# Embedding tower on one core: four passes over the hot tables instead of two

## What was changed

Each pass now covers one chunk, so there are four. One group of ones holds one row of four tables of equal size for that chunk; 24 tables are hot and 15 are gathered, which makes 52 lookups a pass, 208 in all. Tables are loaded four at a time (a quad, each table by two DMAs), and split in halves of a quad. The outer products of chunks 0, 1 and 2 are laid beside the lookups of later chunks, that of chunk 3 comes last. Two accumulators take turns, and the hidden layer gets PSUM of its own. The gathered rows have six slots, not eight. ScalarE's program follows the same order of turns.

```diff
-GATHER_SLOTS = 8
+GATHER_SLOTS = 6
 ROWS_P = 125
+SPRAY_P = 112


 SMALL_J, MID_J = 8, 10
-N_SMALL, N_MID = 17, 8
+N_SMALL, N_MID = 16, 8
 N_HOT = N_SMALL + N_MID
-J = [SMALL_J] * N_SMALL + [MID_J] * N_MID
-TWO = 2
-START = [sum(J[:n]) // TWO for n in range(N_HOT)]
-GROUPS = sum(J) // TWO
-PASSES = 2
-PASS_CHUNKS = CHUNKS // PASSES
-WIDTH = PASS_CHUNKS * CB
-VISITS = PASSES * N_HOT
+QUAD = 4
+QUADS = N_HOT // QUAD
+QUAD_J = [SMALL_J] * (N_SMALL // QUAD) + [MID_J] * (N_MID // QUAD)
+HALF = 2
+UNIT_J = [j // HALF for j in QUAD_J for _ in range(HALF)]
+UNITS = len(UNIT_J)
+UNIT_START = [sum(UNIT_J[:u]) for u in range(UNITS)]
+GROUPS = sum(UNIT_J)
+LOOKUPS = CHUNKS * GROUPS


 ONEHOTS = 5
 NARROWS = 3
-HALVES = 4
-STAGES = 3
-IDS_ROWS = 3
+HALVES = 3
+STAGES = 2
+IDS_ROWS = 2
...
-SUM_AT = (1, 50)
+SUM_AT = (72, 120, 168)
...
-COLD_SUMS_AT = {30 + 3 * u: CHUNK_TILES + u for u in range(CHUNK_TILES)}
-COLD_SUMS_AT.update({88 + 4 * u: 2 * CHUNK_TILES + u for u in range(CHUNK_TILES)})
+COLD_SUMS_AT = {20: 0, 38: 1, 56: 2, 70: 3, 86: 4, 98: 5, 110: 6, 118: 7, 130: 8, 142: 9, 154: 10, 166: 11}
+LAST_SUM_AT = LOOKUPS + 2
+TURNS = SUM_AT[-1] + OUTPUT_AFTER + 3
...
-        stage = sb("stage", [P, STAGES, MID_J * EMB], fp32)
-        halves = sb("halves", [P, HALVES, MID_J, 2 * EMB], fp32r)
-        onehot = sb("onehot", [P, ONEHOTS, TWO * WIDTH], fp32r)
-        narrow = sb("narrow", [P, NARROWS, TWO * WIDTH], bf16)
+        stage = sb("stage", [P, STAGES, QUAD, MID_J * EMB], fp32)
+        halves = sb("halves", [P, HALVES, QUAD, MID_J // HALF, 2 * EMB], fp32r)
+        onehot = sb("onehot", [P, ONEHOTS, QUAD * CB], fp32r)
+        narrow = sb("narrow", [P, NARROWS, QUAD * CB], bf16)
...
-        acc_ps = ps("acc_ps", [P, CHUNKS, CB])
+        y_sb = sb("y_sb", [1, CB], fp32)
+        acc_ps = ps("acc_ps", [P, 2, CB])
+        h_ps = ps("h_ps", [P, 2, CB])
...
+            def load_tables(q):
+                if q >= STAGES:
+                    sp.wait_ge(low_ready, (q - STAGES + 1) * HALF)
+                j = QUAD_J[q % QUADS]
+                for t in range(QUAD):
+                    rows = tables[hot[q % QUADS * QUAD + t]].rearrange("(p j) e -> p (j e)", j=j)
+                    for part in (slice(0, SPRAY_P), slice(SPRAY_P, ROWS_P)):
+                        sp.dma_start(stage[part, q % STAGES, t, 0:j * EMB], rows[part, :])\
+                            .then_inc(table_landed[q % STAGES], 16)
...
+            def high(w):
+                q = w // HALF
+                act.wait_ge(table_landed[q % STAGES], (q // STAGES + 1) * 16 * QUAD * 2)
+                if w >= HALVES:
+                    act.wait_ge(hot_free, groups_before(w - HALVES + 1))
+                rows, hi, _ = rows_of(w)
                 nc.scalar.activation(hi, rows, ACT.Copy).then_inc(high_ready, 1)
...
+            for x in range(TURNS):
+                if x < LOOKUPS:
+                    build(x)
+                    w = UNIT_OF[x]
+                    if x - groups_before(w) == UNIT_J[w % UNITS] - 2 and w + 1 < CHUNKS * UNITS:
+                        low(w + 1)
+                if x == 0:
+                    store_ids()
+                elif x == GROUPS:
+                    split_dense_weights()
+                elif x == SUM_AT[0] - 2:
                     dve.wait_ge(const_landed, 16 * 3)
-                if N_HOT - 1 - CHUNK_TILES <= v < N_HOT - 1:
-                    sum_tile(v - (N_HOT - 1 - CHUNK_TILES))
-                if v == N_HOT - 2:
-                    split_dense_weights()
-            for c in range(PASS_CHUNKS, CHUNKS):
-                if c > PASS_CHUNKS:
+                    nc.vector.tensor_copy(turn_r[:, :], turn_sb).then_inc(turns_ready, 1)
+                    place_dense_weights()
+                    dve.wait_ge(w1d_copied, 1)
+                    dve.wait_ge(pair_w_landed, 16 * 2 * PAIR_LOADS)
+                    last_weights()
+                for c in range(CHUNKS - 1):
+                    if x - SUM_AT[c] == ROTATE_AFTER - 1:
+                        sum_parts(c)
+                    k = step_at(c, x)
+                    if k is not None:
+                        product(c, k)
+                if x in COLD_SUMS_AT:
+                    sum_tile(COLD_SUMS_AT[x])
+                if x == LAST_SUM_AT:
                     for u in range(CHUNK_TILES):
-                        sum_tile(c * CHUNK_TILES + u)
-                sum_parts(c)
-                for k in range(STEPS):
-                    product(c, k)
+                        sum_tile((CHUNKS - 1) * CHUNK_TILES + u)
+            sum_parts(CHUNKS - 1)
+            for k in range(STEPS):
+                product(CHUNKS - 1, k)
...
-                for i in range(TWO):
-                    for a in range(PASS_CHUNKS):
-                        at = i * WIDTH + a * CB
-                        last = nc.tensor.matmul(acc_ps[:, v // N_HOT * PASS_CHUNKS + a, :],
-                                                halves[0:ROWS_P, v % HALVES, g * TWO + i, :],
-                                                onehot[0:ROWS_P, x % ONEHOTS, at:at + CB],
-                                                start=v % N_HOT == 0 and g == 0 and i == 0, stop=False,
-                                                skip_group_check=True)
+                for t in range(QUAD):
+                    last = nc.tensor.matmul(acc_ps[:, x // GROUPS % 2, :], halves[0:ROWS_P, w % HALVES, t, g, :],
+                                            onehot[0:ROWS_P, x % ONEHOTS, t * CB:(t + 1) * CB],
+                                            start=x % GROUPS == 0 and t == 0, stop=False, skip_group_check=True)
                 last.then_inc(hot_free, 1)
...
-            for c in range(PASS_CHUNKS, CHUNKS):
-                add_cold(c)
-                if c > PASS_CHUNKS:
-                    hidden2(c - 1, 0)
-                fold(c)
-                if c > PASS_CHUNKS:
-                    hidden2(c - 1, 1)
-                rotate_first(c)
-                if c > PASS_CHUNKS:
-                    output(c - 1)
-                for k in range(STEPS):
-                    outer_step(c, k)
-                hidden1(c)
-            hidden2(CHUNKS - 1, 0)
-            hidden2(CHUNKS - 1, 1)
-            output(CHUNKS - 1)
+            for x in range(TURNS):
+                if x < LOOKUPS:
+                    look_up(x)
+                if x == LAST_SUM_AT:
+                    add_cold(CHUNKS - 1)
...
+            c = CHUNKS - 1
+            fold(c)
+            rotate_first(c)
+            for k in range(STEPS):
+                outer_step(c, k)
+            hidden1(c)
+            hidden2(c, 0)
+            hidden2(c, 1)
+            output(c)
```

More of the change, by code:

```diff
@@ L112, in tower @@
         wb = late[:, :].rearrange("p (k o) -> p k o", k=PAIR_TILES + 1)
-        ids_first = late[:, 0:WIDTH].bitcast(i32)
+        ids_first = late[:, 0:QUAD * CB].bitcast(i32)
+        ids_raw = late[:, QUAD * CB:QUAD * CB + FLAT].bitcast(i32)
+        ids_h = late[:, QUAD * CB + FLAT:QUAD * CB + FLAT + FLAT // 2].bitcast(fp16)
         z_sb = late[:, 0:2 * CB].rearrange("p (m b) -> p m b", m=2)
@@ L143, in tower @@
         index_landed = [sem(f"index_landed{i}") for i in range(3)]
-        first_landed = sem("first_landed")
+        first_landed = [sem(f"first_landed{i}") for i in range(HALF)]
         first_cast = sem("first_cast")
@@ L189, in tower, with groups_before @@
         y_copied = sem("y_copied")
-        out_landed = [sem(f"out_landed{i}") for i in range(2)]
+        out_landed = sem("out_landed")
         block = ctx.enter_context(nc.Block())
-        def groups_before(v):
-            return v // N_HOT * GROUPS + START[v % N_HOT]
+        def groups_before(w):
+            return w // UNITS * GROUPS + UNIT_START[w % UNITS]
         def directs_before(x):
@@ L201, in narrows_before, with step_at @@
             return x // 2
-        def step_at(c, y):
-            k, off = divmod(y - SUM_AT[c] - STEP_AFTER, STRIDE)
+        def step_at(c, x):
+            k, off = divmod(x - SUM_AT[c] - STEP_AFTER, STRIDE)
             return k if off == 0 and 0 <= k < STEPS else None
+        BEGINS = {groups_before(w): w for w in range(CHUNKS * UNITS)}
+        UNIT_OF = [w for w in range(CHUNKS * UNITS) for _ in range(UNIT_J[w % UNITS])]
         @block.sync
@@ L210, in _, with load_ids @@
             ids_tiles = ids.rearrange("(t p) f -> p t f", p=P)
[L212 to L223, removed]
+            def load_tables(q):
[7 more added lines that the diff above has]
+                            .then_inc(table_landed[q % STAGES], 16)
+            def load_ids(q):
+                if q >= IDS_ROWS:
+                    last = groups_before((q - IDS_ROWS + 1) * HALF)
                     sp.wait_ge(direct_ready, directs_before(last))
                     sp.wait_ge(narrow_ready, narrows_before(last))
[L226 to L230, removed]
+                sp.dma_start(ids_bc[:, q % IDS_ROWS, :].rearrange("p (a b) -> p a b", a=QUAD),
```

(204 more changed lines are left out.)

71 lines of the change are left out of this document (34 added, 37 removed).

## The computation

```python
f_sigma = jnp.sum(inputs, axis=1)                      # e: (2048, 39, 64) -> (2048, 64)
p = (f_sigma[:, :, None] * f_sigma[:, None, :]).reshape(B, E * E)
z = p @ p_weight                                       # (4096, 256)
h = jnp.concatenate([z, dense_ctx], axis=1)            # 256 + 16
h = jnp.maximum(h @ W_top1 + b_top1, 0.0)              # 512
h = jnp.maximum(h @ W_top2 + b_top2, 0.0)              # 256
y = h @ W_top3                                         # 1
```

## Baseline

| What | Value |
|---|---|
| Time, median of 3 runs | 484.5 us (483.94 to 486.92) |
| The profiled execution: time, span | 484.62 us, 482.8 us |
| Busy: TensorE, VectorE, ScalarE, GpSimd | 432.0, 332.7, 259.9, 298.7 us |
| VectorE, ScalarE and TensorE from 60 to 120 us | 53.57, 51.05, 49.84 us of 60 |
| TensorE in lookups, 864 matmuls | 233.6 us |
| Gathers: 224, first and last issued at | 2.8 and 368.3 us |
| Sum of the gathered rows of one tile | 1.725 us, 16 times |
| Longest wait for a table's DMA on the chain | 11.46 us, from 106.21 us on |
| Store of the ids to memory, and first load of ids from there | 8.66 us from 4.83 us on, then 4.32 us |

### Profiler output for the unedited kernel

One profiled execution on the slowest core, in us unless ns is written; L12 is line 12 of the kernel. 1 busy time (PEld: TensorE's weight loads), 2 busy tenths in 40 slices (PEclk: granted clock), 3 DMA queues, 4 the chain that ended last, 5 costly groups with the idle time before them and its releaser, 6 DMA issues.

```text
span 482.8 us, 4211 instructions
## 1 busy us (share of the span) xinstructions
PE 432.0 (89%) x1396; PEld 256.8 (53%) x1396; DVE 332.7 (69%) x402; ACT 259.9 (54%) x203; POOL 298.7 (62%) x228
## 2 busy tenths in 40 slices
PE   0898888878877999999999899999997899999998
PEld 0565555555556656666455566665445444444432
DVE  3788888899999899999633897789334434433310
ACT  2687888888777755655538575646436000320022
POOL 6788888888888888888777787778774000000000
PEclk9999999999997999999999999999999899999999
DMA  5776777867544843534522553442110000000000
GB/s 157 212 236 210 237 223 214 247 212 201 176 127 142 223 133 117 156 116 122 138 70 81 139 151 97 118 131 83 23 25 14 12 0 1 0 0 0 1 0 0
DMA packets 37698, 54.89 MB, mean 114 GB/s; under 512 B 8942, under 2 KB 14574, under 8 KB 37676
## 3 DMA queue, kind: packets, MB, share of 16 engines
q1 hardware_dynamic: 30500, 47.25, 32.0%
q0 software_dynamic: 7168, 7.35, 7.3%
q10 hardware_dynamic: 8, 0.01, 0.0%
HBM read 54.25 MB, written 0.21 MB: 113 GB/s over the span
## 4 chain that ended last, share of the span: by engine, by line
PE 59%; DVE 15%; ACT 11%; issue 9%; DMA 5%; SPq 1%; ACTq 0%
PE z_ps L664 21%; PE acc_ps L575 19%; ACT onehot L334 9%; PE z_ps L631 6%; DVE narrow L442 5%; DVE onehot L442 4%; PE z_ps L623 3%; PE rot_ps L623 3%; PE rot_ps L599 3%; DVE cold_sum L449 2%; DMA stage<-in_tbl 2%; DMA ids_rows<-ids_h 2%; DVE halves L429 1%; ACT halves L328 1%; PE acc_ps L639 1%
## 5 line engine op out<-in xcount | busy, mean ns | idle before, releaser
L309 POOL DMA_INDIRECT gathered<-in_tbl,index x224 | 298.5, 1333 | 70.3 <-issue 68.0
L575 PE MATMUL acc_ps<-onehot,halves 125*128 125x512 f32 x864 | 233.6, 415 | 44.7 <-ACT onehot L334 32.7
L334 ACT ACTIVATE onehot<-narrow 125x2048 fp32r<-125x2048 bf16 x108 | 206.1, 1913 | 87.6 <-DVE narrow L442 86.2
L575 PEld LDWEIGHTS acc_ps<-onehot,halves 125*128 125x128 f32 x864 | 162.3, 194 | 115.7 <-ACT onehot L334 51.2
L442 DVE TENSOR_SCALAR onehot<-ids_bc,row_sb 125x2048 fp32r<-125x2048 f16 x108 | 139.1, 1288 | 4.7 <-DMA ids_bc<-ids_rows 3.5
L664 PE MATMUL z_ps<-prod,wa 128*128 128x512 f32 x256 | 122.0, 599 | 0.6 <-DVE prod L509 0.6
L509 DVE TENSOR_TENSOR prod<-rot_ps,s_rep 128x512 f32<-128x512 f32 x68 | 46.6, 688 | 52.5 <-PE rot_ps L599 52.5
L442 DVE TENSOR_SCALAR narrow<-ids_bc,row_sb 125x2048 bf16<-125x2048 f16 x108 | 80.8, 749 | 0.1
L664 PEld LDWEIGHTS z_ps<-prod,wa 128*128 128x128 f32 x256 | 48.6, 191 | 44.4 <-issue 38.7
L429 DVE TENSOR_TENSOR halves<-stage,halves 125x512 fp32r<-125x512 f32 (+1 forms) x50 | 36.5, 731 | 47.5 <-ACT halves L328 47.1
L599 PE MATMUL rot_ps<-s_parts,turn_r 128*128 128x512 f32 x68 | 51.3, 765 | 1.9 <-DVE s_parts L496 1.9
(11 more groups left out here) (39 smaller groups left out, 79.4 us busy)
## 6 DMA issues: line engine op xcount, KB each, us to landing
ids_bc<-ids_rows SPq DMA_DIRECT2D x49, 512.0 KB, 5.3
stage<-in_tbl SPq DMA_DIRECT2D x34, 250.0 KB
stage<-in_tbl SPq DMA_DIRECT2D x16, 312.5 KB
gathered<-in_tbl,index POOLq DMA_INDIRECT x224, 4.2
wa<-in_pair_a SPq DMA_DIRECT2D x17, 128.0 KB, 4.0
late<-in_pair_b SPq DMA_DIRECT2D x17, 128.0 KB, 7.7
w_sb<-in_W_top SPq DMA_DIRECT2D x2, 512.0 KB, 5.6
late<-in_ids_hot SPq DMA_DIRECT2D x1, 512.0 KB, 6.0
```

Source lines behind the costliest of these rows:

```text
L309: nc.gpsimd.indirect_dma_start(out=gathered[:, slot, g, :], out_offset=None, in_=tables[f], in_offset=bass.IndirectOffsetOnAxis(ap=index[: ...
L334: nc.scalar.activation(onehot[0:ROWS_P, x % ONEHOTS, :], narrow[0:ROWS_P, x // 2 % NARROWS, :], ACT.Copy)\
L575: last = nc.tensor.matmul(acc_ps[:, v // N_HOT * PASS_CHUNKS + a, :], halves[0:ROWS_P, v % HALVES, g * TWO + i, :], onehot[0:ROWS_P, x % O ...
```

## Timing with the edit

New time over old: 1.012, so slower.

The changed kernel takes 490.48 us (median of 4 runs, 489.56 to 491.88), the kernel before 484.22 us beside it (4 runs). The ratio is 1.012 (95% interval 1.007 to 1.017): slower by 1.2%. The profiled execution took 491.01 us, with a span of 489.2 us.

A forecast was written before the change was run, and what follows sets the result against it. VectorE was taken to bound the first pass, TensorE later: first outer product near 135 us, its end near 203, two rounds to 403, some 7 us of waiting, then 71.8 and about 3 more, giving 485 us, range 468 to 500.

The forecast's parts named there:

- the course up to the join: From start to chunk 2's hidden layers: first outer product near 135 us, its end near 203, two rounds to 403.
- some 7 us of waiting for sums: Behind 403 us, TensorE waits some 7 us for the last four sums, as the add precedes chunk 2's hidden layers.
- the outer product taken from the end is paid for earlier: Whole kernel: the shorter tail is paid for by a slower start and only 80 lookups, not 108, without outer products.
- the end: From chunk 2's hidden layers to the end: 71.8 us as before, and about 3 more.
- the late copy of the last sum: Behind chunk 2's hidden layers: the last sum is copied only after chunk 2's output, about 3 us more.
- the pace of the first pass: First pass, VectorE full: four lookups take 5.6 us, not 5.05, as a split of 1,024 elements takes 1.23 us.
- lookup 8: At the start: about 27 us until the ids have gone through memory and this lookup can start.
- way to slower: Later rounds: VectorE, about 90 us of work per 100, holds TensorE up and gathers come late: 497 us; chance of slower 0.36.
- just in time: Gathers over the whole kernel: 240 at 1.64 us, ending near 400 us, just soon enough.
- way to faster: First pass: the 11.5 us DMA wait falls away and VectorE keeps ahead: 472 us; chance of faster 0.36.

## Looking back

### Why the prediction came near, and which term was too small

The prediction was 485 us, next to no change, with a range of 468 to 500 us; its chances (0.36 faster, 0.28 the same, 0.36 slower) took no side. Measured were 490.5 us, against 484.2 us before: slower by 1.2%. The range held, and the sum was 5.5 us short. Of that, 4.4 us lie in the profiled span (489.2 us, where the sum's terms add up to 484.8); the rest comes from taking such a sum, which makes a span, for a time: the profiled execution took 491.01 us, 1.8 us more than its span.

**Main cause.** The kernel became slower at the join between chunk 2 and chunk 3, behind the last lookup; the stages ahead of it became 1.45 us shorter. In the kernel before, the sums, the add, the copy and the fold of chunk 3 ran beside TensorE's hidden layers of chunk 2; its four sums, from 409.5 to 416.1 us, cost TensorE no wait. In the changed kernel they stand by themselves. TensorE stands from 401.65 to 406.47 us, while VectorE sums four tiles of gathered rows. It stands again for most of 428.2 to 434.0 us, since the accumulator of chunk 3 is copied only after the output of chunk 2; and it runs at a lower granted clock behind both (0.50 from 406 to 409.6 us, 0.56 from 434 to 441 us). With three of the four sums made beside the lookups, and the add, copy and fold of chunk 3 laid between the hidden layers of chunk 2, the kernel took 476.5 us, a ratio of 0.980 to the kernel before instead of 1.012. With the sums moved alone the ratio was 0.997, so each part is worth about half.

**Right: the course up to the join.** The prediction had the hidden layers of chunk 0 begin near 203 us, and two more rounds (from the hidden layers of one chunk to those of the next) lead to 403 us, with some 7 us of waiting for sums behind them. They begin at 204.6, 307.6 and 409.6 us. Also right: that the outer product taken from the end is paid for earlier. All stages ahead of the hidden layers of chunk 2 were together only 1.45 us shorter, though eight lookups had gone.

**Too small: the end.** The prediction put the stretch from the hidden layers of chunk 2 to the end at the 71.8 us of the kernel before "and now about 3 more", for the late copy of the last sum. It was 79.6 us, 7.85 more. Of this, the eight matmuls of the first hidden layer took 5.26 us, not 3.70 (+1.6, at the lower clock); the chain from there to chunk 3's first outer step, by its other steps, +3.3 (434.04 - 409.59 = 24.45 us, where before 430.64 - 411.04 = 19.60 us, less the 1.6); and from that step on +3.0 (489.2 - 434.04 = 55.16, not 52.16), because the first steps run at the lower clock again: 3.78 us for four matmuls, not 1.91. So the order of the steps was sized well (3.3 us, against about 3); what the prediction put at nothing is the clock behind two pauses, 4.6 us of the 7.85. With the end reordered the granted clock stays at 1.00 and the stretch is 71.65 us. The Trainium skill, in "TensorE: Matmul & The Clock Gate", section "HAM oscillation — how this bites in real kernels", describes a kernel whose TensorE waits for data between stretches of matmuls: its clock is lowered across the wait, and the next stretch starts cold. The trace agrees, with matmuls 0.86 us apart behind the pause and 0.43 us apart from 413 us on.

**Wrong, without harm: the pace of the first pass.** The prediction read VectorE's 53.57 of 60 us busy as full, and added the dearer split to the 5.05 us that four lookups took: 5.6 us. In the changed kernel four lookups and a split take 4.97 us (timeline of VectorE; columns: start us, us, engine, line, operation):

```profile
103.31 1.21 DVE L441 TENSOR_TENSOR halves<-stage,halves 125x1024 fp32r<-125x1024 f32 x1
104.44 0.78 DVE L459 TENSOR_SCALAR narrow<-ids_bc,row_sb 125x2048 bf16<-125x2048 f16 x1
105.15 1.35 DVE L459 TENSOR_SCALAR onehot<-ids_bc,row_sb 125x2048 fp32r<-125x2048 f16 x1
106.42 0.74 DVE L459 TENSOR_SCALAR narrow<-ids_bc,row_sb 125x2048 bf16<-125x2048 f16 x1
107.08 1.28 DVE L459 TENSOR_SCALAR onehot<-ids_bc,row_sb 125x2048 fp32r<-125x2048 f16 x1
108.28 1.21 DVE L441 TENSOR_TENSOR halves<-stage,halves 125x1024 fp32r<-125x1024 f32 x1
```

Neighbours overlap by some 0.08 us, so 5.4 us of durations fit into 4.97. And before, VectorE waited for ScalarE's high half ahead of 19 splits from 20 to 160 us, 12.8 us in all: the doubled split was paid for from those waits. Over 72 lookups that alone puts the sum some 11 us too high ((5.6 - 4.97) / 4 x 72). The first stage came out at 204.6 us, near the 203 predicted, since other terms lay the other way: lookup 8 started at 30.1 us, not 27, and some 3.4 us of weight preparation, put at nothing in the prediction, stand on VectorE ahead of the first outer product. Those two are 6.5 us, and the rest was not taken apart. That the course came out so close was in part luck.

**The two rivals.** The prediction's way to slower was that VectorE holds TensorE up in the later rounds and the gathers come late. VectorE's part was real and small: with two of the four tables of every block left unsplit, the rounds fell from 103.0 and 102.0 to 100.9 and 100.7 us. The gathers, which the prediction had end "just in time", matter in the first stage, up to the hidden layers of chunk 0. With half the splitting that stage ended at 203.8 us (204.6 in the changed kernel), with a fifth fewer gathers at 203.9, and with both at 191.6 us. So VectorE and GpSimd bind the first stage together, and relief for one is taken by the other. With half the splitting, though, the 10.6 us for which VectorE waited stand behind one gather of 14.5 us, so that GpSimd's share at its usual pace is not shown. The way to faster, that the DMA wait of 11.5 us in the first pass falls away, did happen: from 20 to 120 us VectorE was busy for 99.65 us of 100. That it brought so little is only argued: the first lookup started later (at 21.3 us, not 11.4), and VectorE was then full.

### What to carry to other kernels

Where work is moved from a tail into a pipeline, the new join deserves its own sum: list what the last stage's first instruction waits for, on every engine in program order, and lay those short steps between the matmuls of the stage before. When a run that relieves one engine shows nothing, look at what that engine now waits for, and relieve both at once before calling it harmless. A high busy share is not a full engine: its waits, however short, are what a dearer instruction can still use.

### What the runs showed of the hardware

A gather's time on GpSimd goes with what VectorE does. In a run of the changed kernel with two of the four tables of every block left unsplit (timeline of GpSimd; start us, us, engine, line, operation; idle before):

```profile
90.53 14.51 POOL L321 DMA_INDIRECT gathered<-in_tbl,index  x1 [0.30 <-issue]
...
105.34 1.08 POOL L321 DMA_INDIRECT gathered<-in_tbl,index  x1 [0.30 <-issue]
...
106.73 0.94 POOL L321 DMA_INDIRECT gathered<-in_tbl,index  x1 [0.30 <-issue]
```

While VectorE waits (106 to 116.6 us) a gather takes 0.94 us; beside groups of ones it takes mostly 1.55 us, and one, beside VectorE's unbroken work from 90 to 105 us, shows 14.5 us. It is no accident of one execution: with a fifth of the gathers left out besides, one took 14.50 us, at 91.1 us. In the changed kernel the longest is 5.6 us, at 90.2 us. The Trainium skill, in "SBUF — State Buffer", section "SBUF: two separate sides", says that VectorE, in some of its modes, uses a pair of ports that it shares with GpSimd, that one of the two holds them for a whole instruction, and that GpSimd can't write the descriptors of its DMAs while VectorE holds them. The 0.94 and 1.55 us are in line with that. Which of VectorE's instructions hold the ports, and what made the one of 14.5 us so long, was not isolated: in the changed kernel VectorE was busy for 99.65 of the 100 us from 20 to 120 us, and most gathers beside it took 1.55 us.
